# Mixture of experts: rows finished block by block in the experts' stage and scattered to the output

## The diff under test

- A row of `sorted_in` becomes 516 floats: 256 of the normed input, 256 of 2x, then alpha, the token's number and two zeros. `att` takes this shape in SBUF, `xn` and `alpha` become parts of it, and `route` scatters the whole row. Blank rows are written as attention opens instead of in `attention_out`, and carry a token number past the output's end.
- `experts` is unrolled over its 39 blocks. For each it forms 2x + alpha * y, the statistics and the norm, and scatters the 128 rows straight to the output by their token numbers; numbers out of bounds are dropped.
- `finish` and `sorted_out` are gone.

```diff
 # attention
+                pool.memset(blank[:, 0:2 * DM + 1], 0.0).then_inc(blank_set, 1)
+                pool.memset(blank[:, 2 * DM + 1:ROW], float(PAST)).then_inc(blank_set, 1)
...
+                pool.wait_ge(blank_set, 2)
+                pool.dma_start(D["sorted_in"].rearrange("(b p) n -> p b n", p=P),
+                               blank[:].unsqueeze(1).to_broadcast([P, BLOCKS, ROW])).then_inc(blank_out, 16)
                 pool.wait_ge(v_set, 1)
...
+                pool.wait_ge(blank_out, 16)
 # attention_out
-                pool.dma_start(D["sorted_in"].rearrange("(b p) n -> p b n", p=P),
-                               zeros[:].unsqueeze(1).to_broadcast([P, BLOCKS, DM])).then_inc(zero_out, 16)
...
-                    pool.tensor_tensor(xn[:, at, :], R.y[n][:], R.y[n][:], ALU.add).then_inc(kept, 1)
+                    pool.tensor_tensor(att[:, at, DM:2 * DM], R.y[n][:], R.y[n][:], ALU.add).then_inc(kept, 1)
...
-                    pool.tensor_copy(att[:, at, :], R2.y[n][:]).then_inc(kept2, 1)
+                    pool.tensor_copy(att[:, at, 0:DM], R2.y[n][:]).then_inc(kept2, 1)
 # route
+                pool.iota(att[:, :, 2 * DM + 1], pattern=[[P, TT]], base=0, channel_multiplier=1,
+                          allow_small_or_imprecise_dtypes=True).then_inc(named, 1)
+                pool.memset(att[:, :, 2 * DM + 2:ROW], 0.0).then_inc(named, 1)
...
-                nc.vector.reciprocal(alpha[:], ex[:]).then_inc(step, 1)
+                nc.vector.reciprocal(att[:, :, 2 * DM], ex[:]).then_inc(step, 1)
 # experts, GpSimd (new)
+                for i in range(BLOCKS):
+                    pool.wait_ge(x_in[i % NX], 16 * (i // NX + 1))
+                    if i >= NO:
+                        pool.wait_ge(rows_out[i % NO], 16 * (i // NO))
+                    pool.tensor_copy(token[i % NO][:], xb[i % NX][:, 2 * DM + 1:2 * DM + 2]).then_inc(token_ready, 1)
+                    pool.wait_ge(rs_ready, i + 1)
+                    pool.tensor_scalar(o[i % NO], s[i % 2], mv[:, i % 2, 0:1], rs[:, i % 2:i % 2 + 1],
+                                       ALU.subtract, ALU.mult).then_inc(norm_ready, 1)
+                    pool.wait_ge(norm_ready, i + 1)
+                    pool.wait_ge(token_ready, i + 1)
+                    pool.indirect_dma_start(D["out_rows"][:], bass.IndirectOffsetOnAxis(ap=token[i % NO][:, 0:1], axis=0),
+                                            o[i % NO], None, bounds_check=L - 1, oob_is_err=False
+                                            ).then_inc(rows_out[i % NO], 16)
 # experts, ScalarE (new; called for block i - 1 behind the ReLUs of block i)
+                def spread(i):
+                    act.wait_ge(mv_ready, i + 1)
+                    if i >= 2:
+                        act.wait_ge(rs_ready, i - 1)
+                    nc.scalar.activation(std[:, i % 2:i % 2 + 1], mv[:, i % 2, 1:2], ACT.Sqrt,
+                                         bias=eps[:, 0:1]).then_inc(std_ready, 1)
 # experts, VectorE (new)
+                def spread(i):
+                    dve.wait_ge(std_ready, i + 1)
+                    if i >= 2:
+                        dve.wait_ge(norm_ready, i - 1)
+                    nc.vector.reciprocal(rs[:, i % 2:i % 2 + 1], std[:, i % 2:i % 2 + 1]).then_inc(rs_ready, 1)
+
+                def row_sums(i):
+                    xi = xb[i % NX]
+                    if i >= 2:
+                        dve.wait_ge(norm_ready, i - 1)
+                    dve.wait_ge(y_ready, i + 1)
+                    nc.vector.scalar_tensor_tensor(out=s[i % 2], in0=y[i % 2], scalar=xi[:, 2 * DM:2 * DM + 1],
+                                                   in1=xi[:, DM:2 * DM], op0=ALU.mult, op1=ALU.add).then_inc(sum_ready, 1)
+                    dve.wait_ge(sum_ready, i + 1)
+                    dve.bn_stats(bst[:, i % 2, :], s[i % 2]).then_inc(stat_ready, 1)
+                    dve.wait_ge(stat_ready, i + 1)
+                    if i >= 2:
+                        dve.wait_ge(std_ready, i - 1)
+                    dve.bn_aggr(mv[:, i % 2, :], bst[:, i % 2, :]).then_inc(mv_ready, 1)
...
+                for i in range(BLOCKS):
+                    if i + 1 < BLOCKS:
+                        take_hidden(i + 1)
...
+                    if i + 2 < BLOCKS:
+                        take_x(i + 2)
+                    if i:
+                        spread(i - 1)
+                    dve.wait_ge(y_mm, i + 1)
+                    nc.vector.tensor_tensor(y[i % 2], p_y[:], b2[:, e, :], ALU.add).then_inc(y_ready, 1)
+                    row_sums(i)
+                spread(BLOCKS - 1)
...
+ROW = 2 * DM + 4
+NX = 4
+NO = 3
+PAST = 2 * L
-    "sorted_in": ((BLOCKS * P, DM), F32), "sorted_out": ((BLOCKS * P, DM), F32),
+    "sorted_in": ((BLOCKS * P, ROW), F32),
-            with Mem(nc) as st:
-                finish(nc, st.sem, D, keep)
```

More of the change, by code:

```diff
@@ L1273, in qkv_attention @@
         mask1 = m.sb("s6_mask1", [P, TC])
+        blank = m.sb("s6_blank", [P, ROW])
+        blank_set, blank_out = S("blank_set"), S("blank_out")
         p_1 = [m.ps(f"s6_p_1{i}", [P, TC]) for i in range(R1B)]
@@ L1647, in attention_out @@
 def attention_out(nc, S, D, keep):
-    xn, att, aff = keep["xn"], keep["att"], keep["aff"]
+    att, aff = keep["att"], keep["aff"]
     with Mem(nc) as m:
@@ L1656, in attention_out @@
         cent = m.sb("s7_cent", [P, KD, E1])
-        zeros = m.sb("s7_zeros", [P, DM])
         ident = keep["ident"]
@@ L1669, in attention_out @@
         w_loaded = S("w_loaded")
-        zeros_ready, zero_out = S("zeros_ready"), S("zero_out")
         ya_in, xr_in = [S(f"ya_in{i}") for i in range(2)], [S(f"xr_in{i}") for i in range(2)]
@@ L1703, in _ @@
             def _(pool):
-                pool.memset(zeros[:], 0.0).then_inc(zeros_ready, 1)
                 pool.sem_inc(kept, FREE)
                 pool.sem_inc(kept2, FREE)
-                pool.wait_ge(zeros_ready, 1)
-                pool.dma_start(D["sorted_in"].rearrange("(b p) n -> p b n", p=P),
-                               zeros[:].unsqueeze(1).to_broadcast([P, BLOCKS, DM])).then_inc(zero_out, 16)
                 for e in range(E1):
@@ L1732, in _ @@
                     keep_input(NC - 2, n)
-                pool.wait_ge(zero_out, 16)
             @block.tensor
@@ L1872, in route @@
 def route(nc, S, D, keep):
-    att, aff, alpha, slot, expert_of = (keep[n] for n in ("att", "aff", "alpha", "slot", "expert_of"))
+    att, aff, slot, expert_of = (keep[n] for n in ("att", "aff", "slot", "expert_of"))
     with Mem(nc) as m:
@@ L1908, in route @@
         NCONST = 6 + E1
+        named = S("named")
         with nc.Block() as block:
@@ L1933, in _ @@
                                    pattern=[[1, P]], channel_multiplier=-1).then_inc(consts, 1)
+                pool.wait_ge(named, 2)
                 pool.wait_ge(slots_ready, 1)
@@ L2023, in experts @@
     N3 = 3
-    TURNS = BLOCKS // N3
     with Mem(nc) as m:
@@ L2028, in experts @@
         b2 = m.sb("s9_b2", [P, E1, DM])
+        eps = m.sb("s9_eps", [P, 1])
         ident = keep["ident"]
[L2031 to L2036, removed]
+        area = keep["att"][:].rearrange("p t r -> p (t r)")
+        h = [area[:, i * DF:(i + 1) * DF] for i in range(N3)]
+        hT = [area[:, (N3 + i) * DF:(N3 + i + 1) * DF].rearrange("p (k t) -> p k t", t=P) for i in range(N3)]
+        xb = [area[:, 2 * N3 * DF + i * ROW:2 * N3 * DF + (i + 1) * ROW] for i in range(NX)]
+        AT = 2 * N3 * DF + NX * ROW
+        xT = [area[:, AT + i * DM:AT + (i + 1) * DM].rearrange("p (k t) -> p k t", t=P) for i in range(N3)]
+        AT += N3 * DM
+        y = [area[:, AT + i * DM:AT + (i + 1) * DM] for i in range(2)]
+        AT += 2 * DM
+        s = [area[:, AT + i * DM:AT + (i + 1) * DM] for i in range(2)]
+        AT += 2 * DM
+        o = [area[:, AT + i * DM:AT + (i + 1) * DM] for i in range(NO)]
+        bst = m.sb("s9_bst", [P, 2, 6])
+        mv = m.sb("s9_mv", [P, 2, 2])
+        std = m.sb("s9_std", [P, 2])
+        rs = m.sb("s9_rs", [P, 2])
+        token = [m.sb(f"s9_token{i}", [P, 1], U32) for i in range(NO)]
         p_x = m.ps("s9_p_x", [P, KD, P])
@@ L2040, in experts, with expert @@
         p_y = m.ps("s9_p_y", [P, DM])
-        vec_in = S("vec_in")
-        x_in = [S(f"x_in{i}") for i in range(N3)]
-        y_out = [S(f"y_out{i}") for i in range(N3)]
+        vec_in, eps_ready = S("vec_in"), S("eps_ready")
+        x_in = [S(f"x_in{i}") for i in range(NX)]
         x_turned, xT_ready, h_mm, h_taken = S("x_turned"), S("xT_ready"), S("h_mm"), [S("h0_taken"), S("h1_taken")]
         h_turned, hT_ready = S("h_turned"), [S("hT0_ready"), S("hT1_ready")]
[L2046 to L2053, removed]
+        y_mm, y_ready, sum_ready, stat_ready, mv_ready = (
+            S("y_mm"), S("y_ready"), S("sum_ready"), S("stat_ready"), S("mv_ready"))
+        std_ready, rs_ready, token_ready, norm_ready = S("std_ready"), S("rs_ready"), S("token_ready"), S("norm_ready")
```

(217 more changed lines are left out.)

## The program it belongs to

```python
def _L1_ffn_ref(...):
    x = input_features.reshape(-1, Df)
    aff = x @ centroids.T
    assign = jnp.argmax(aff, axis=1)
    order = jnp.argsort(assign)
    xs = x[order]; es = assign[order]
    alpha = jax.nn.sigmoid(...aff of the expert chosen...)
    for e in range(nE):
        h = _layernorm(xs, ln_g[e], ln_b[e])
        h = jax.nn.relu(h @ w1[e].T + b1[e])
        ye = xs + h @ w2[e].T + b2[e]
        y = y + jnp.where((es == e)[:, None], ye, 0.0)
    out_sorted = alpha * y + (1.0 - alpha) * xs
    return out_sorted[inv]                 # back in token order
...
x = _layernorm(x + _L1_attn_ref(...))
x = _layernorm(x + _L1_ffn_ref(x, ...))
```

## The kernel as it stood

| | us |
|---|---|
| time, median of 3 runs | 3592.21 (3585.02 to 3593.65) |
| profiled execution, its own time | 3585.74 |
| span of the profiled execution | 3583.9 |
| TensorE busy | 3083.9 (86%) |
| VectorE busy | 2656.9 (74%) |
| ScalarE busy | 2033.9 (57%) |
| GpSimd busy | 1013.5 (28%) |

### One profiled run, no edit

The page is one execution under the profiler, slowest core; times in us unless marked ns, Lnnn a source line. Parts: engine busy times, 40 slices in busy tenths (PEclk is TensorE's granted clock), DMA queues, the critical chain, the costliest instruction groups (busy, mean ns, idle before and its releaser), DMA issues. The chain is left out here.

```text
span 3583.9 us, 46729 instructions
## 1 busy us (share of the span) xinstructions
PE 3083.9 (86%) x14616; PEld 1365.2 (38%) x14617; DVE 2656.9 (74%) x4941; ACT 2033.9 (57%) x4072; POOL 1013.5 (28%) x860
## 2 busy tenths in 40 slices
PE   8958778778778689999999999999999997729993
PEld 3324334334335454223333333333333323616662
DVE  6768898888894548888888888998876763613335
ACT  6866666666661134666777777677777765202221
POOL 0018777788873124110011000110000103230003
PEclk9869899898889899999999999999999999759997
DMA  3352344343423136000010001100000002541113
GB/s 145 121 171 77 111 104 105 81 102 89 114 63 124 61 96 179 19 7 13 16 39 19 7 7 38 29 13 7 20 3 3 4 2 68 187 162 32 32 32 103
DMA packets 176451, 233.42 MB, mean 65 GB/s; under 512 B 34946, under 2 KB 112004, under 8 KB 175860
## 3 DMA queue, kind: packets, MB, share of 16 engines
q1 hardware_dynamic: 169732, 208.97, 20.6%
q0 software_dynamic: 6512, 21.89, 1.7%
HBM read 156.76 MB, written 73.66 MB: 64 GB/s over the span
## 5 line engine op out<-in xcount | busy, mean ns | idle before, releaser
L1555 ACT ACTIVATE xt<-s_p 128x512 f32<-128x512 f32 (+3 forms) x2304 | 1114.9, 582 | 483.1 <-PE s_p L1451 481.5
L1577 DVE TENSOR_REDUCE s_mx<-s_p 128x1 f32<-128x512 f32 x1792 | 1096.7, 680 | 170.0 <-PE s_p L1440 169.7
L1440 PE MATMUL s_p<-s_ks,s_qs 96*128 96x512 bf16 (+3 forms) x2304 | 821.7, 366 | 36.3 <-DVE s_mx L1577 27.9
L1451 PE MATMUL s_p<-s_qs,s_ks 99*128 99x512 bf16 (+3 forms) x2304 | 821.6, 365 | 20.4 <-ACT xt L1555 11.0
L691 PE MATMUL s_p_y<-s_hC,ident 128*128 128x512 f32 x1024 | 552.5, 658 | 146.7 <-POOL s_hC L529 146.6
L529 POOL TENSOR_TENSOR s_hC<-s_h,s_rep_c 128x2048 f32<-128x2048 f32 x128 | 580.4, 4536 | 177.8 <-DVE s_h L645 131.0
L1406 POOL TENSOR_SCALAR_AFFINE_SELECT xt<-xt 128x128 f32<-128x128 f32 x512 | 150.7, 294 | 1445.7 <-ACT xt L1555 1420.7
L1470 PE MATMUL s_p_oT<-xt,s_v 128*17 128x512 f32 (+3 forms) x4608 | 517.0, 565 | 0.0
L1440 PEld LDWEIGHTS s_p<-s_ks,s_qs 96*128 96x128 bf16 x2304 | 223.1, 97 | 525.4 <-DVE s_mx L1577 298.3
L645 DVE TENSOR_TENSOR_SCAN s_h<-s_dA,s_state,s_p_op 128x512 f32<-128x512 f32 x256 | 326.2, 1278 | 85.6 <-ACT s_state L572 49.8
L1451 PEld LDWEIGHTS s_p<-s_qs,s_ks 99*128 99x128 bf16 x2304 | 222.1, 97 | 343.6 <-ACT xt L1555 233.5
(11 more groups left out here) (225 smaller groups left out, 2926.7 us busy)
## 6 DMA issues: line engine op xcount, KB each, us to landing
s_rep_c<-bc SPq DMA_DIRECT2D x32, 1024.0 KB, 8.9
s_rep_b<-bc SPq DMA_DIRECT2D x16, 1024.0 KB, 8.5
qk<-s_ks SPq DMA_DIRECT2D x66, 128.0 KB
sz<-s_sz SPq DMA_DIRECT2D x32, 256.0 KB, 2.3
u<-s_u SPq DMA_DIRECT2D x32, 256.0 KB, 2.4
delta<-s_delta SPq DMA_DIRECT2D x32, 256.0 KB, 2.0
s_delta<-delta SPq DMA_DIRECT2D x32, 256.0 KB, 3.0
s_u<-u SPq DMA_DIRECT2D x32, 256.0 KB, 3.5
```

Of the source, the lines that this page charges most:

```text
L1440: mm = nc.tensor.matmul(p[:, 0:w], qs[0:SR, q_slot(ph), hh * TC + i * P:hh * TC + (i + 1) * P], ks[0:SR, k_slot(G, kc), hh * TC:hh * TC + ...
L1451: nc.tensor.matmul(p_2[k % R2B][:, off:TC], ks[0:SR + 3, k_slot(G, g), hh * TC + x * P:hh * TC + (x + 1) * P], qs[0:SR + 3, q_slot(ph), hh ...
L1555: nc.scalar.activation(pt[j % RPQ][:, hh, off:TC], p_2[k % R2B][:, off:TC], ACT.Exp, scale=DH ** -0.5).then_inc(exp_ready, 1)
L1577: nc.vector.reduce_max(mx[:, ph % 2, hh * 4 + i, kc:kc + 1], p_1[n % R1B][:, 0:w], AXX).then_inc(s1_taken, 1)
```

## Forecast, written ahead of the run

The prediction took the end as a chain of stages with barriers between, TensorE limiting the experts' stage and the finishing stage running alone. 3592 − 48 − 5 + 4 + 3 = 3546 us, between 3528 and 3565.

## Measured

Faster: a run takes 0.53% less time than it did.

| | before | after |
|---|---|---|
| time, median of 5 runs each (us) | 3588.87 (3585.02 to 3593.65) | 3572.23 (3564.47 to 3573.67) |
| ratio, 95% interval | | 0.9947 [0.9931, 0.9962] |
| span of the profiled execution | 3583.9 | 3562.7 |
| TensorE / VectorE / GpSimd busy | 3083.9 / 2656.9 / 1013.5 | 3081.7 / 2657.5 / 1084.2 |

The kernel is 0.5% faster, where 1.3% had been forecast. A stage is taken from its first instruction to that of the next (attention: GpSimd's first fill; output projection: the load of its weights; routing: the first load of the second weights; experts: the first load of rows).

A forecast was written before the change was run, and what follows sets the result against it.

The forecast's parts named there:

- The finishing stage goes (53 us) and leaves a tail of 5, so −48: Kernel's end: finishing work moves into the experts' blocks without TensorE waiting; only the last block's tail stays, 5 us net: −48.
- The danger named, 1.6 us more in every block: Experts' blocks: longer VectorE work delays the hidden half to TensorE, 62 us in all, ending about 3608; slower given 0.06.
- the reciprocal, put at 177 ns: Experts' blocks: one of four operations added on VectorE, 177 ns of about 1.2 us added per block.
- The zero fill leaves the output projection, so −5: Output projection: 5.0 MB of zero fill leaves a stage with DMA engines 0.81 busy; −5 us, an estimate.
- The routing scatter moves rows of twice the size, so +4: Routing: 32 scatters of 967 ns bound by GpSimd; rows double to 2,064 bytes while second weights load; +4 us.
- The blank rows are written while DMA is 0.64 busy and first products may wait, so +3: Opening of attention: 10.3 MB of blank rows written with DMA already 0.64 busy; first products may wait; +3 us.

## Afterwards

### Why the time fell by a third of what was forecast

The main cause: the blank rows, 10.3 MB, were moved to the opening of attention, where they hold the DMA engines while the first q and k parts are stored and read back. Attention grew by 23.4 us, from 1722.4 to 1745.8. With the same write moved to the middle of attention and nothing else changed, attention took 1720.6 us and the kernel 3544.0 us, a ratio of 0.9883 to the kernel before instead of 0.9947.

Point by point, the prediction of 3546 us was a sum of four terms.

- *The finishing stage goes (53 us) and leaves a tail of 5, so −48.* Right in sum: the stage of 53.7 us is gone and the experts' stage is 4.5 us longer, −49.2. The reason held too: TensorE is the limit there, busy for all of a 50 us stretch, and VectorE's added operations end 2.07 us before TensorE's next product arrives. The danger named, 1.6 us more in every block, did not come. The closeness of the number is partly luck. What follows TensorE's last product grew from 2.8 to 10.3 us, a tail of 7.5 us net and not 5; the part up to that product became 3.0 us shorter, which was not forecast and whose cause no run here shows. (Of the added operations the reciprocal, put at 177 ns, stands in no row of those cited; it measured 152.)
- *The zero fill leaves the output projection, so −5.* Wrong in sign: the stage went from 112.4 to 119.3 us. The step that failed is that a transfer taken out of a stretch with the DMA engines 0.81 busy frees them for what waits. The fill (5.1 MB, not 5.0) stood in GpSimd's queue ahead of 8.4 MB of weights, which nothing in this stage waits for. Without it the weights start at once, beside the stage's first loads, and what VectorE waits ahead of the stage's 16 sums, for TensorE's products and the residual loads together, rises from 36.3 to 43.7 us. Two runs start from the kernel with the blank rows moved to the middle of attention, where this stage takes 118.3 us. Holding the weights back until the first residual loads had landed brought it to 105.4 us and the kernel from 3544.0 to 3533.1. Putting the fill back, into an unused tensor, brought the stage from 118.3 to 115.6, so this order explains part of the growth by itself; about 3 us of it stay open.
- *The routing scatter moves rows of twice the size, so +4.* Too much: +1.1. GpSimd sets its pace, at 973 ns an instruction for 967 before.
- *The blank rows are written while DMA is 0.64 busy and first products may wait, so +3.* This is the term that cost the forecast most, and its size is the step that failed: the wait was named, but the 3 us came without working, and it measured 23.4. In the 19 us from the first store the write took 93.9% of the engines, and the kernel's own queue moved 0.49 MB instead of 3.19. The stores of the parts free the buffers that ScalarE fills, and the loads behind them feed the first products; that is a chain in order of time, and 23.4 of the write's 38.9 us from issue to landing are added to it. The size was within reach: at the 296 GB/s that the output projection moved with its engines 0.81 busy, 10.3 MB fill all engines for some 28 us, an estimate. With half of the bytes there, attention took 1731.6 us, 11.0 more than with the write in its middle. Nothing later makes the delay good: the last output tile of attention comes 23.3 us later in the stage than before, as the first did by 23.7.

The two misses, 20.4 us in attention and 11.9 in the output projection, less 2.9 in routing, 1.2 in the experts' stage with its tail, and 3.4 by which the part ahead of attention happened to be shorter (the two kernels are the same there), make the 24.8 us between the forecast of −46 and the −21.2 of the profile.

The Trainium skill's page "DMA: Bandwidth & Descriptors", section "Queues, rings and completion order", says that each DMA engine takes turns between the queues that have work, and drains a whole packet of one before it turns to the next. By that rule a queue of larger packets would get more of the bytes. The trace agrees in direction: the blank rows went in packets of 4.1 KB (6.45 MB in 1563) and the stores in packets of 1.0 KB (0.49 MB in 503). In number the packets stood 3 to 1, not 1 to 1; no run here shows whether the profile's packets are those of the page. Nor does the size of a packet settle the shares here: in the output projection the weights went in packets of 3.9 KB (3.03 MB in 780) and left SyncE's queue 1173 packets in 11 us, while the fill of 1 KB rows put back there went in packets of 4.1 KB (1.75 MB in 427) and left it 1932.

### What to carry to other kernels

Price a transfer that nobody waits for by what it delays, not by its size or by the idle share of the DMA engines: look for the first stores and loads of the stage that are a chain, and keep bulk traffic out of that stretch. The same 10.3 MB cost about 23 us as attention opens and nothing that can be seen in its middle, where they slowed SyncE's loads as well but nothing needed them at once. When a transfer is taken away, ask what stood behind it in its queue and will now start sooner.

### What the runs showed of the hardware

- GpSimd's queue can crowd out SyncE's: with a fill of 2,064-byte rows under way, SyncE's nine stores took 18.95 us to issue instead of 6.44, and its queue moved 0.49 MB in 19 us instead of 3.19.
- An indirect scatter costs GpSimd the same for rows of 2,064 bytes (973 ns) as of 1,024 (967); from issue to landing it took 6.2 us instead of 2.4 (medians). The scatter with a bounds check to the output took GpSimd 1218 ns.
- A subtract-and-multiply of 128x256 took 1220 ns on GpSimd; on VectorE, in the finishing stage before, it took 418 ns.
